# Field and image transfers of the Fourier layers: fewer and longer loads, stores begun by two engines

**Profiler page.** The page is one execution under the profiler, slowest core; times in us unless marked ns, Lnnn a source line. Parts: engine busy times, 40 slices in busy tenths (PEclk is TensorE's granted clock), DMA queues, the critical chain, the costliest instruction groups (busy, mean ns, idle before and its releaser), DMA issues. The chain is left out here.

```text
span 3317.0 us, 190338 instructions
## 1 busy us (share of the span) xinstructions
PE 2535.5 (76%) x87568; PEld 1563.2 (47%) x87568; DVE 2022.1 (61%) x3193; ACT 992.3 (30%) x1530; POOL 640.9 (19%) x806
## 2 busy tenths in 40 slices
PE   3478888886779999677999977671647885599999
PEld 1235555553356666444666653220236664244444
DVE  4546666664558888564878765005446766467766
ACT  2522222222423333141333224001101111267776
POOL 3002333111014431101444210000025552000000
PEclk8768888887889999887999998795867775799999
DMA  5045555553569999536989873794222220388987
GB/s 167 12 112 120 121 119 121 121 118 93 145 196 291 290 289 294 155 108 202 290 282 292 281 229 133 291 419 68 60 65 66 68 57 15 61 131 141 141 143 111
DMA packets 304777, 532.13 MB, mean 160 GB/s; under 512 B 81912, under 2 KB 128632, under 8 KB 299512
## 3 DMA queue, kind: packets, MB, share of 16 engines
q1 hardware_dynamic: 295432, 522.14, 57.7%
q10 hardware_dynamic: 9136, 7.09, 1.0%
HBM read 314.35 MB, written 214.78 MB: 160 GB/s over the span
## 5 line engine op out<-in xcount | busy, mean ns | idle before, releaser
L884 ACT ACTIVATE p_v<-p_ps,k_scale_bias 128x1024 f32<-128x1024 f32 x384 | 441.8, 1201 | 1156.0 <-PE p_ps L738 1139.3
L865 POOL COPY k_xm<-p_sp 64x288 f32<-64x288 f32 x384 | 268.9, 700 | 1472.8 <-DVE p_sp L304 1456.0
L299 DVE STREAM_TRANSPOSE p_at<-p_ps 128x1024 f32<-128x1024 f32 x192 | 228.5, 1229 | 392.3 <-PE p_ps L272 392.3
L294 DVE STREAM_TRANSPOSE p_vt<-p_v 128x1024 f32<-128x1024 f32 x384 | 451.2, 1214 | 9.1 <-ACT p_v L884 9.1
L738 PEld LDWEIGHTS p_ps<-k_idfty,p_t 32*64 32x64 f32 x24576 | 316.4, 146 | 210.9 <-issue 210.6
L738 PE MATMUL p_ps<-k_idfty,p_t 32*64 32x64 f32 x24576 | 347.3, 251 | 25.7 <-issue 25.7
L2098 DVE TENSOR_TENSOR x_ht<-x_ht,x_mask 128x384 f32<-128x384 f32 x512 | 261.3, 555 | 146.3 <-ACT x_ht L2069 95.5
L2069 ACT ACTIVATE x_ht<-x_ph,w_b 128x384 f32<-128x384 f32 x576 | 303.3, 578 | 138.5 <-PE x_ph L2121 138.5
L747 PEld LDWEIGHTS p_ps<-p_vt 128*32 128x32 f32 x24576 | 249.7, 111 | 151.2 <-issue 148.5
L747 PE MATMUL p_ps<-p_vt 128*32 128x32 f32 x24576 | 265.6, 202 | 55.4 <-issue 55.4
L272 PE MATMUL p_ps<-p_vt,k_dfty 32*32 32x512 f32 x6144 | 275.6, 716 | 29.8 <-issue 15.3
(11 more groups left out here) (306 smaller groups left out, 2995.7 us busy)
## 6 DMA issues: line engine op xcount, KB each, us to landing
field<-p_v SPq DMA_DIRECT2D x768, 256.0 KB, 6.4
p_v<-field SPq DMA_DIRECT2D x128, 1024.0 KB
x_mask<-expert_weights SPq DMA_DIRECT2D x32, 1536.0 KB, 15.0
l_v<-field SPq DMA_DIRECT2D x16, 2048.0 KB, 25.8
k_xm<-field SPq DMA_DIRECT2D x12, 2048.0 KB, 25.0
k_mixw<-in_L_tok_fw_dram SPq DMA_DIRECT2D x16, 1152.0 KB, 10.5
at_cf<-state_coefficients SPq DMA_DIRECT2D x32, 384.0 KB
p_v<-in_x_dram SPq DMA_DIRECT2D x512, 4.0 KB
```

Source lines behind the costliest of these rows:

```text
L294: return nc.vector.transpose(cols(vt), cols(px.rearrange("p (g m) -> p g m", g=G)))
L299: return nc.vector.transpose(at[:, s], ps[:, 2 * s:2 * s + 2].rearrange("p a (x c) -> p c a x", c=C))
L865: nc.gpsimd.tensor_copy(view[64 * k:64 * k + 64, :, j, :, G * i:G * i + G], sp[64 * j:64 * j + 64, :, :, 16 * k:16 * k + M1].rearrange("p ...
L884: nc.scalar.activation(field[:, 2 * q:2 * q + 2, CH * half:CH * half + CH], ps[:, e, 2 * q:2 * q + 2, :], ACT.Relu, bias=bias, scale=scale ...
```

**Timings so far.**

- time, median of three runs: 3316.49 us (3312.4 to 3327.63)
- the profiled execution: its own time, its span: 3318.84 us, 3317.0 us
- TensorE matmul busy (PE): 2535.5 us, 76%
- VectorE busy (DVE): 2022.1 us, 61%
- ScalarE busy (ACT): 992.3 us, 30%
- first layer, 190 to 770 us: PE busy, granted clock, DMA share, GB/s: 490.42 us, 0.84, 0.52, 121
- second layer, 860 to 1380 us: the same: 440.98 us, 0.94, 0.85, 264
- third layer, 1440 to 1970 us: the same: 457.36 us, 0.92, 0.81, 256

**Computes.**

```python
h = jnp.concatenate([x, gx, gy], axis=-1)      # image and two coordinate planes
v = jnp.transpose(h @ p_w + p_b, (0, 3, 1, 2))
for i in range(4):
    x1 = _fourier_layer(v, W1, W2)             # rfft2, mix the low modes, irfft2
    x2 = jnp.einsum('bcxy,cd->bdxy', v, w_w[i]) + w_b[i][None, :, None, None]
    v = batch_norm(x1 + x2)                    # over batch and pixels
    if i < 3:
        v = jax.nn.relu(v)
out = jnp.einsum('bcxy,cu->bxyu', v, q_w) + q_b
```

**Patch.** The field in HBM and in the input buffer is ordered by half, then quarter, then pixel (`h a m`, was `a h m`), so a half of a block's row is one run of 8 KB for a load where it was four of 2 KB; stores still write runs of 2 KB. The image pixels of a half are read by two strided transfers where it was eight. Sync begins both loads of the next block and then the store of the first half; ScalarE begins the store of the second half behind its evictions. TensorE's operand addresses follow the new order.

```diff
--- before.py
+++ after.py
@@ -778,12 +778,19 @@
         n_s = ctx.enter_context(nc.sbuf_tensor(f"n_s{tag}", [C, 8], F32))
         n_1 = ctx.enter_context(nc.sbuf_tensor(f"n_1{tag}", [P, P if first else 1], F32))
         u_in, u_out = [s.u_in0, s.u_in1], [s.u_out0, s.u_out1, s.u_out2, s.u_in2]
-        loads, before = (8, 4) if first else (1, 0)
+        loads, before = (2, 4) if first else (1, 0)
         view = spectra(K)
         M = mix_buffers(K, ps, vt[:, :, :].rearrange("p g m -> p (g m)"))
         raw, PB = None, K["images"] // NP
         if first:
             raw = v[:, 1:3].rearrange("p q m -> p (q m)")[:, 0:4 * PB * HALF].rearrange("p (q j b m) -> p q j b m", q=2, j=2, m=HALF)
+        def store_half(eng, i, half):
+            b = i % 2
+            for a in range(4):
+                rows, cols = slice(C * a, C * a + C), slice(CH * half, CH * half + CH)
+                field = V[i].rearrange("(g c) (h a m) -> a h c g m", g=G, a=4, h=2)[a, half]
+                eng.dma_start(field, v[rows, 1 + b].rearrange("p (g m) -> p g m", g=G)[:, :, cols]).then_inc(u_out[2 * b + half], 16)
+
         block = ctx.enter_context(nc.Block())
 
         @block.sync
@@ -792,21 +799,15 @@
                 at_least(eng, s.um_done, 2 * i - 1 + half if i else 0)
                 if first:
                     img = images.rearrange("(n g) (r a b) y -> n g a r (b y)", g=G, r=4, a=4)[i]
-                    for g in range(G):
-                        for r in range(2 * half, 2 * half + 2):
-                            eng.dma_start(v[C * g:C * g + 1, 0].rearrange("o (a r m) -> o a r m", a=4, r=4)[:, :, r],
-                                          img[g:g + 1, :, r]).then_inc(u_in[half], 16)
+                    for r in range(2 * half, 2 * half + 2):
+                        eng.dma_start(v[0:P:C, 0].rearrange("g (h a r m) -> g h a r m", h=2, a=4, r=2)[:, half, :, r - 2 * half], img[:, :, r]).then_inc(u_in[half], 16)
                 else:
-                    eng.dma_start(v[:, 0].rearrange("p (a m) -> p a m", a=4)[:, :, CH * half:CH * half + CH],
-                                  V[i].rearrange("p (a m) -> p a m", a=4)[:, :, CH * half:CH * half + CH]).then_inc(u_in[half], 16)
+                    eng.dma_start(v[:, 0, 4 * CH * half:4 * CH * half + 4 * CH], V[i][:, 4 * CH * half:4 * CH * half + 4 * CH])\
+                        .then_inc(u_in[half], 16)
 
             def store(i, half):
-                b = i % 2
                 eng.wait_ge(s.uo_ready, 4 * i + 2 * half + 2)
-                for a in range(4):
-                    rows, cols = slice(C * a, C * a + C), slice(CH * half, CH * half + CH)
-                    eng.dma_start(V[i].rearrange("(g c) (a m) -> a c g m", g=G, a=4)[a][:, :, cols],
-                                  v[rows, 1 + b].rearrange("p (g m) -> p g m", g=G)[:, :, cols]).then_inc(u_out[2 * b + half], 16)
+                store_half(eng, i, half)
 
             if first:
                 channel_weights(eng, s, K, par, layer, 0, s.w_in)
@@ -830,7 +831,7 @@
                 mix_parameters(eng, s, K, par, layer)
                 for half in range(2):
                     for g in range(G):
-                        eng.dma_start(v[C * g + 1:C * g + 4, 0].rearrange("p (a m) -> p a m", a=4)[:, :, CH * half:CH * half + CH],
+                        eng.dma_start(v[C * g + 1:C * g + 4, 0].rearrange("p (h a m) -> p h a m", h=2, a=4)[:, half],
                                       K["grid_px"].rearrange("p (a m) -> p a m", a=4)[:, :, CH * half:CH * half + CH])\
                             .then_inc(u_in[half], 16)
                     load(0, half)
@@ -848,10 +849,10 @@
             for i in range(n):
                 if i < 4:
                     load_weights(eng, s.mixw_in, K, fw, layer + 1, i)
-                for half in range(2):
-                    if i + 1 < n:
-                        load(i + 1, half)
-                    store(i, half)
+                if i + 1 < n:
+                    load(i + 1, 0)
+                    load(i + 1, 1)
+                store(i, 0)
             eng.wait_ge(s.next_in, 64)
             for b in range(4):
                 eng.wait_ge(u_out[b], 64 * len(range(b // 2, n, 2)))
@@ -891,6 +892,8 @@
             for i in range(n):
                 evict(i, 0, 0)
                 evict(i, 1, 1)
+                act.wait_ge(s.uo_ready, 4 * i + 4)
+                store_half(act, i, 1)
 
         @block.vector
         def _(dve):
@@ -975,7 +978,7 @@
                 pe.nop(nofuse=True)
                 for a in range(4):
                     for g in range(G):
-                        rows, col = slice(C * g, C * g + depth), 1024 * a + CH * half
+                        rows, col = slice(C * g, C * g + depth), CH * (4 * half + a)
                         nc.tensor.matmul(ps[C * a:C * a + C, e, g, :], weights[rows, C * g:C * g + C], v[rows, 0, col:col + CH],
                                          start=True, stop=False, skip_group_check=True)
                 if half == 0:
@@ -1217,10 +1220,11 @@
 
                 m = k // 4
                 for bank in range(8):
+                    at = CH * (4 * (bank % 2) + bank // 2)
                     for e in range(2):
                         t = order[k + e] // 8
                         ins = nc.tensor.matmul(ps[C * t:C * t + C, bank, :], w_px[:, m, :],
-                                               v[(k + e) % NV][:, CH * bank:CH * bank + CH], start=(m == 0), stop=(m == 7),
+                                               v[(k + e) % NV][:, at:at + CH], start=(m == 0), stop=(m == 7),
                                                skip_group_check=True)
                     if k == n - 2:
                         ins.then_inc(s.sum_done, 1)
```

**After the run.** The kernel now needs 5.8% less time.

| | before | after |
|---|---|---|
| time, median | 3319.19 us, 4 runs (3312.4 to 3327.63) | 3127.86 us, 4 runs (3124.81 to 3129.87) |
| ratio to before, 95% interval | | 0.9422 [0.9397, 0.9446] |
| the profiled execution: span | 3317.0 us | 3126.6 us |
| first to last pixel product (L979, now L982), first layer | 186.7 to 769.5: 582.8 us | 186.3 to 650.0: 463.7 us |
| the same, second layer | 872.6 to 1363.0: 490.4 us | 751.4 to 1211.8: 460.4 us |

The kernel is faster by 5.8%. The three layers give 119.1 + 30.0 + 34.4 = 183.5 us of the 190.4 us between the two spans. Lines of the page after: span, busy time, granted clock and DMA share in 40 slices, one queue, one group, and the issues with KB each.

The account below looks back on a forecast made before the run. Issuing transfers on sync was taken to bound the first layer, and waits for the field's second half to delay the middle layers. 3316.5 - 146 (first layer) - 50 (middle layers) = 3120 us, 8 in 10 between 3080 and 3172.

Parts of the forecast that it names:

- Sync's issuing is the first layer's bound: First layer: issuing transfers on sync, four stores 3.0 us and eight image loads 6.0 us, twice, bounds an iteration at 18.13 us.
- The first layer falls to TensorE's own sequence, 13.4 us: First layer: an iteration becomes a middle layer's without its wait, 14.33 - 0.95 = about 13.4 us.
- The size of that term, 146 us: First layer: 4.7 us saved an iteration over 31 iterations, 146 us.
- The middle layers lose their wait, 50 us: Middle layers: TensorE's waits for the field's second half sum to 55.8 us, of which 50 were counted as gained.
- The reasons given for that wait's end: Middle layers: second load issued some 1.5 us earlier, ahead of the stores, and in runs of 8 KB.
- ScalarE issues for about 3 us at no cost: ScalarE, busy 30% of the run, issues its stores for about 3 us an iteration in idle time.
- The strongest way to the other side: Middle layers: both queues' stores and loads collide, evictions come 3 us late, 64 iterations lose 190 us: 3360 us; slower 0.02.

**Why the prediction was right, and where its terms were off.**

The main cause of the 191 us: issuing transfers on sync bounded the first layer, and two strided image loads a half in place of eight ended that (119 us in the first layer, 125 us of the kernel's time with this edit alone). The rest, 64 us in the two middle layers, is the order of issue: the second-half load of the next block now goes out before the stores. The kernel before with the image loads alone took 3192.1 us (ratio 0.962), with the order alone 3243.0 us (0.979), with both and nothing else of the change 3124.4 us (0.943), against 3127.9 us for the whole change (0.942).

- **Sync's issuing is the first layer's bound: right.** Twenty-four issues at 0.75 us on average were 18.1 us an iteration, with no gap between them. With 12 issues, all on sync, it ran in 13.43 us, and with the order alone changed, which keeps 24, in 17.96.
- **The first layer falls to TensorE's own sequence, 13.4 us: right.** It measured 13.43. Behind the gaps TensorE had also run slowly: the granted clock of the layer's stretch was 0.84 and became 0.93, and 128 products of the inverse transform took 2.26 us behind a gap and 1.8 us without one, and 1.6 to 1.7 us after the change. Faster products alone would only have waited longer for sync, whose issues had no gap; that is argued, not run.
- **The size of that term, 146 us: too large, 119 us measured.** The prediction took 4.7 us over 31 iterations. The last 27 gave 27 x (18.20 - 13.43) = 129 us, but the second and third cost 66.9 us where they had cost 57.8. There TensorE stalls with no releaser shown, for 4.59, 5.14 and 5.34 us, while the 1152 KB loads of the next layer's weights and the block stores are under way. These stalls end 1.3 to 1.4 us behind a 16 KB packet of the instruction queue, as 33 of the 40 such stalls of over 1 us in the layers do (190 to 2000 us), so by this timing TensorE waits there for its code. With the weight loads moved four iterations later the two iterations took 54.6 us and the kernel 3109.2 us. The term left the start of the layer out.
- **The middle layers lose their wait, 50 us: right in kind, too small.** They gained 30.0 + 34.4 = 64 us. The waits, 55.8 us by the trace, went whole and not for 50 of them. In the last 28 iterations of each layer they had been 27.4 and 27.3 us, and these iterations got shorter by 26.5 and 34.2 us. In the third layer the granted clock of this stretch rose too, from 0.97 to 1.00; that the 7 us beyond its waits are the clock's is an estimate by difference. That the sum came out so near, 3120 us forecast and 3127.9 measured, is in part luck: one term was 27 us too large, the other 14 too small, and 7 us came from outside the layers.
- **The reasons given for that wait's end: the earlier issue was right, the 8 KB runs idle.** The kernel before with nothing but the order of issue changed ran its second layer in 13.42 us an iteration, with runs of 2 KB. With the old field order the changed kernel took 3129.7 us, at the same DMA share of 0.89 in a steady stretch of the second layer.
- **ScalarE issues for about 3 us at no cost: the size was off.** Its four stores took 4.9 us in the first layer, still within the 8.4 us in which it waits for TensorE. They also brought nothing: without them, and with the old field order, the kernel took 3124.4 us.
- **The strongest way to the other side, stores of both queues running against each other and the loads, at 3360 us:** it did not happen in this change. With the ScalarE stores alone the kernel came near that time, 3353.5 us, 1.2% slower than before, but not by late evictions as that way had it: in the second layer ScalarE still waited 8.4 to 8.8 us for TensorE ahead of each block's first eviction. The eight image loads a half remained, and the issues of sync slowed from 0.75 to 0.83 us on average, so the first layer kept 17.94 us an iteration. In the second layer the period rose from 14.42 to 15.33 us, as the second-half load went out behind sync's stores and together with ScalarE's. That the two slow each other in the DMA engines was not measured by itself.

On the shared issue: eight stores begun by two engines took 6.18 us in the changed kernel, and eight in a row on sync 7.39 us with the image loads and the order alone, so the second issuer saves a sixth and not half. In the kernel before with the ScalarE stores alone, an image load took sync 1.34 us to issue while ScalarE was issuing and 0.66 otherwise. The Trainium skill, page "Perfetto Trace Analysis", section "DMA Instruction — HWDGE (DVE, Sync)", says that the sequencers share one descriptor generator, which is locked for exclusive use while it works for one of them. The trace agrees by the 1.34 against 0.66 us, but does not single this cause out, as issues behind several stores slow down on one queue too. The Trainium skill, page "DMA: Bandwidth & Descriptors", section "Issuing engines are not separate DMA queues", says that beginning transfers from several engines saves only the sequencer's time. The run without the ScalarE stores agrees, at 3124.4 us.

About 7 us of the 190 lie outside the three layers (4 between them, nearly 3 behind the third) and were not traced to a cause.

**What to carry to other kernels.**

Count the issues of a queue over one iteration: if their sum is the period, merge small strided transfers first, and only then think of bytes. Put the load that the next iteration waits for ahead of stores that nobody waits for, before moving stores to a second queue; moved alone they can make the kernel slower. A steady period times all iterations overstates a gain, since the first iterations of a stage have other limits.

**What the runs showed of the hardware that was not expected.**

- Two issuing engines give little more issue rate than one. Sync's issue went from 0.75 to 0.83 us on average with ScalarE's stores beside it, and eight stores took 6.18 us on two queues and 7.39 us on one.
- An issue has no fixed price. In the kernel before, four stores took 0.44, 0.43, 0.70 and 1.29 us, the two image loads behind them 1.20 and 1.07, and each later one 0.57.
- A load of 1 MB takes 0.338 us to issue in runs of 8 KB and 0.524 us in runs of 2 KB (medians of 128), but moves at the same 312 to 313 GB/s in the mix of loads and stores here.
- TensorE stalled for about 5 us at a time, with no releaser, in the first iterations of a layer, each time until 1.3 to 1.4 us behind the end of a 16 KB packet of the instruction queue. Two of three such stalls nearly vanished once 1152 KB loads were moved away from them.
